# Four stacked graph layers on one core: one-hot tiles built without paired keys, and one of twelve builds moved from VectorE to ScalarE

## Chip, cores and metric

The kernel runs on one core of a Trainium2 chip. The metric is the time of one execution on the device in microseconds, as the median of repeated runs. Engines are written as in the profile: PE is TensorE's matmul, PEld its weight load, DVE is VectorE, ACT ScalarE, POOL GpSimd, SP SyncE.

## What is computed

A graph has N = 12500 nodes with 48 features and E = 200000 edges (`src`, `dst`, a weight and 16 attributes each), sorted by `dst`. Four layers follow each other, each as `x = layernorm(x + layer(x))`. The stage around the change serves the first one, ten hops of a weighted sum over the edges:

```python
def step(f, _):
    msg = f[src] * edge_weight[:, None]
    agg = jax.ops.segment_sum(msg, dst, num_segments=n)
    f = (1.0 - ALPHA) * agg + ALPHA * feat_0
    return (f, None)
out, _ = jax.lax.scan(step, feat, None, length=K)      # K = 10
```

The second layer is a three-layer perceptron on every edge with a mean over its target's edges. The third normalises by the degrees of both ends (the out-degree, `segment_sum(ones, src)`, comes out of the stage of the change). The fourth is a graph convolution with batch normalisation.

## The kernel before

Gather and scatter of the hops are matmuls with 0/1 matrices ("one-hots"). The nodes lie as 98 tiles of 128 (`NB` = 98). The edges are sorted once into `NGRP` = 25 groups; each group has 99 slot columns of 128 slots (`NSB` = 99), that is 98 by source tile and one for overflow. A slot holds two small numbers: the source's row within its tile (`lo_key`) and the row of the destination (`dst_key`), or -1 where it is empty.

The order of the work, with the stretch in which the profiled execution does it:

1. Loads, checks, ranks, and `place_slots()`'s first block, which puts the edges into their slots (to 1190 us).
2. **Decode** (lines 1014 to 1078, 1190 to 1247 us). SP and ACT move the planes with DMAs; then DVE splits the packed words in a chain of instructions, each of which waits for the one before. The last two (L1076, L1077) write both keys as bfloat16, each key twice side by side (`lo_pairs`, `dst_pairs`).
3. **Packing** (lines 1080 to 1159, 1247 to 1614 us), the stage of the change. A loop of 25 groups, each in `NBATCH` = 6 batches of 18, 16, 16, 16, 16, 16 source tiles (`NSRC`) and 18, 16, 16, 16, 16, 17 scatter tiles (`NTILE`).
4. Ten hops that read the packed matrices from DRAM, then the other layers (1614 us to the end).

In the packing stage every engine has its own instruction stream, and they meet at semaphores. For batch `b` of group `d`:

- DVE waits for `turned_done` of the batch two before, builds the source one-hots of the batch (L1106: 128 x 2048 comparisons for 16 tiles, 2304 for 18, 2176 for 17) into one of two buffers `hot_src`, then waits until the last group's DMA of this batch has landed (`sent[b]`) and builds the scatter one-hots (L1108) straight into `packed`. Both go through the helper `equal_pairs`, so the profile shows both as L183. In the last batch DVE also builds `hi_hot` (L1105).
- PE waits for the source one-hots and for a free PSUM buffer (`g_kept` of the batch two before). With each source tile as the stationary operand it makes a matmul against one column of ones (L1123, the out-degrees) and a transpose (L1128).
- ACT waits for the transposes and for `sent[b]`, then copies them from PSUM to float8 in `packed`, 1024 columns at a time (L1141).
- SP waits for ACT's and DVE's parts of the batch, in that order, and sends the batch to DRAM with one DMA (L1154). It takes the batches strictly in turn.

POOL does nothing in this stage. The helper of before, whose pairs let each key be read as two neighbouring elements:

```python
def equal_pairs(to, values, key_pairs):
    shape = [to.shape[0], to.shape[1], to.shape[2] // 2, 2]
    return nc.vector.tensor_tensor(to.rearrange("p k (h c) -> p k h c", c=2),
                                   values[:, 0:to.shape[2]].rearrange("p (h c) -> p h c", c=2).unsqueeze(1).broadcast_to(shape),
                                   key_pairs.unsqueeze(2).broadcast_to(shape), ALU.is_equal)
```

Of the kernel before, what the change touches and what calls it, by code (L numbers as in the profile page):

```python
# [9 lines left out]
P = 128  # L10
# [5 lines left out]
BF16 = mybir.dt.bfloat16  # L16
# [17 lines left out]
def build(nc, x, src, dst, edge_attr, edge_weight, W1, b1, W2, b2, W3, b3, L2_W, L2_b,  # L34
# [31 lines left out]
    with ctx:  # L66
# [109 lines left out]
        def onehots(to, which):  # L176

            return nc.vector.tensor_tensor(to, iota[:, 0:to.shape[2]].unsqueeze(1).broadcast_to(to.shape),
                                           which.unsqueeze(2).broadcast_to(to.shape), ALU.is_equal)

        def equal_pairs(to, values, key_pairs):
            shape = [to.shape[0], to.shape[1], to.shape[2] // 2, 2]
            return nc.vector.tensor_tensor(to.rearrange("p k (h c) -> p k h c", c=2),  # L183
                                           values[:, 0:to.shape[2]].rearrange("p (h c) -> p h c", c=2).unsqueeze(1).broadcast_to(shape),
                                           key_pairs.unsqueeze(2).broadcast_to(shape), ALU.is_equal)

        def slot_sems(name):
            return [sem(f"{name}{u}") for u in range(SLOTS)]
# [722 lines left out]
        def place_slots():  # L911
# [102 lines left out]
            plane = [part(9900 + i * SLOTW, SLOTW) for i in range(4)]  # L1014
            slots_v = slots.rearrange("p (d q s) -> p d q s", q=QB4, s=NSB)
            lo_key, dst_key = part(0, SLOTW), part(SLOTW, SLOTW)
            lo_pairs, dst_pairs = (part(at, SLOTW, BF16).rearrange("p (s c) -> p s c", c=2) for at in (14900, 17400))
            moved, m_zero, d_step = local("slots_moved"), local("slots_zeroed"), local("decode_step")
            with nc.Block() as block:
                def move(eng, v):  # L1020
                    n = 0
                    for q in range(QB4):
                        rows = slice(q * CAP, (q + 1) * CAP)
                        for h in range(2):
                            frm = slots_v[(v * 2 + h) * CAP:(v * 2 + h + 1) * CAP, :, :, :]
                            to = plane[v * 2 + h].rearrange("p (d s) -> p d s", s=NSB)[rows, :, :]
                            if h == 0:
                                eng.dma_start(to, frm[:, :, q, :]).then_inc(moved, 16)
                            elif q:
                                eng.dma_start(to, frm[:, :, q - 1, :]).then_inc(moved, 16)  # L1030
                            else:
                                eng.dma_start(to[:, 1:NGRP, :], frm[:, 0:NGRP - 1, QB4 - 1, :]).then_inc(moved, 16)

                @block.sync
                def _(sp):
                    sp.wait_ge(m_zero, 2)
                    move(sp, 0)

                @block.scalar
                def _(act):  # L1040
                    act.wait_ge(m_zero, 2)
                    move(act, 1)

                @block.vector
                def _(dve):
                    nc.vector.memset(plane[1][0:CAP, 0:NSB], 0.0).then_inc(m_zero, 1)
                    nc.vector.memset(plane[3][0:CAP, 0:NSB], 0.0).then_inc(m_zero, 1)
                    n = [0]

                    def link(ins):  # L1050
                        n[0] += 1
                        ins.then_inc(d_step, 1)
                        dve.wait_ge(d_step, n[0])

                    dve.wait_ge(moved, 16 * 4 * QB4)
                    a, src_n, dst_n = (plane[i].bitcast(I32) for i in (1, 2, 3))
                    filled = plane[0]
                    link(nc.vector.tensor_tensor(wslot[:, :], plane[2], plane[3], ALU.add))
                    link(nc.vector.tensor_tensor(plane[0], plane[0], plane[1], ALU.add))
                    link(nc.vector.tensor_copy(a, plane[0]))  # L1060
                    link(nc.vector.tensor_scalar(dst_n, a, 14, None, ALU.arith_shift_right))
                    link(nc.vector.tensor_copy(dst_key, dst_n))
                    link(nc.vector.tensor_scalar(src_n, a, P - 1, None, ALU.bitwise_and))
                    link(nc.vector.tensor_copy(lo_key, src_n))
                    link(nc.vector.tensor_scalar(filled, dst_key, 0.5, None, ALU.is_gt))

                    ov = [c.rearrange("p (d s) -> p d s", s=NSB)[:, :, NB] for c in (a, dst_n, lo_key)]
                    link(nc.vector.tensor_scalar(ov[1], ov[0], 16383, None, ALU.bitwise_and))
                    link(nc.vector.tensor_scalar(ov[1], ov[1], 7, None, ALU.arith_shift_right))
                    link(nc.vector.scalar_tensor_tensor(idx_ov[:, 0:NGRP], ov[2], float(NB), ov[1], ALU.mult, ALU.add))  # L1070
                    link(nc.vector.tensor_copy(idx_ov[:, NGRP:NGRP + 1], idx_ov[:, 0:1]))
                    link(nc.vector.tensor_copy(part(28900 + P, NGRP), ov[1]))
                    link(nc.vector.scalar_tensor_tensor(lo_key, lo_key, 1.0, filled, ALU.add, ALU.mult))
                    link(nc.vector.tensor_scalar(lo_key, lo_key, -1.0, None, ALU.add))
                    link(nc.vector.tensor_scalar(dst_key, dst_key, -1.0, None, ALU.add))
                    link(nc.vector.tensor_copy(lo_pairs, lo_key.unsqueeze(2).broadcast_to([P, SLOTW, 2])))  # L1076
                    link(nc.vector.tensor_copy(dst_pairs, dst_key.unsqueeze(2).broadcast_to([P, SLOTW, 2])))  # L1077
            clear([moved, m_zero, d_step])

            packed = part(4950, ROW_COLS)  # L1080
# [5 lines left out]
            hi_hot = part(28900 + 2 * P, NB // 2 + 1, BF16)[:, 0:NB]  # L1086
            deg_zero = local("degrees_zeroed")
            sent_seen, both_seen = (local(f"pack_{n}") for n in ("sent_seen", "both_seen"))

            def src_tiles(b):  # L1090
                return hot_src[b % 2][:, 0:NTILE[b] * P].rearrange("p (t e) -> p t e", e=P)

            def s_part(b):
                return packed[:, BATCH_AT[b] + G_COLS[b]:BATCH_AT[b] + BATCH_COLS[b]].bitcast(BF16)
# [1 line left out]
            with nc.Block() as block:  # L1096
                @block.vector
                def _(dve):
                    nc.vector.memset(degrees, 0.0).then_inc(deg_zero, 1)
                    with dve.Fori(0, NGRP) as d:  # L1100
                        for b in range(NBATCH):
                            at = bass.ds(d * NSB + FIRST_TILE[b], NTILE[b])
                            dve.wait_ge(turned_done, d * NBATCH + (b + 1))
                            if NTILE[b] > NSRC[b]:
                                nc.vector.tensor_scalar(hi_hot, iota[:, 0:NB], hi_key[:, bass.ds(d, 1)], None, ALU.is_equal)  # L1105
                            equal_pairs(src_tiles(b), iota_b, lo_pairs[:, at, :]).then_inc(src_hot, 1)  # L1106
                            dve.wait_ge(sent[b], d * 16 + 16)
                            equal_pairs(s_part(b).rearrange("p (t e) -> p t e", e=P), iota_b, dst_pairs[:, at, :]).then_inc(s_hot, 1)  # L1108
                    dve.wait_ge(turned_done, NGRP * NBATCH + 2)
                    nc.vector.tensor_copy(outdeg[:, :], degrees)  # L1110

                @block.tensor
                def _(pe):
# [3 lines left out]
                    with pe.Fori(0, NGRP) as d:  # L1117
                        for b in range(NBATCH):
                            pe.wait_ge(src_hot, d * NBATCH + (b + 1))
                            pe.wait_ge(g_kept, d * NBATCH + (b + 1))  # L1120
                            for i in range(NSRC[b]):
                                s = FIRST_TILE[b] + i
                                nc.tensor.matmul(degrees[:, s:s + 1], src_tiles(b)[:, i, :], ones_b[:, 0:1], start=False, stop=True,  # L1123
                                                 skip_group_check=True)
                            if NTILE[b] > NSRC[b]:
                                nc.tensor.matmul(degrees, src_tiles(b)[:, NSRC[b], :], hi_hot, start=False, stop=True, skip_group_check=True)
                            for i in range(NSRC[b]):
                                m = nc.tensor.transpose(turned[b % 2][:, i * P:(i + 1) * P], src_tiles(b)[:, i, :], ident_b[:, :])  # L1128
                            m.then_inc(turned_done, 1)

                @block.scalar
                def _(act):
                    with act.Fori(0, NGRP) as d:
                        for b in range(NBATCH):
                            act.wait_ge(turned_done, d * NBATCH + (b + 3))
# [3 lines left out]
                            for i in range(0, NSRC[b], 8):  # L1139
                                n = min(8, NSRC[b] - i)  # L1140
                                m = nc.scalar.copy(g_part[:, i * P:(i + n) * P], turned[b % 2][:, i * P:(i + n) * P], saturate=True)  # L1141
                            m.then_inc(g_kept, 1)

                @block.sync
                def _(sp):
                    for b in range(NBATCH):
                        sp.sem_inc(sent[b], 16)
                    with sp.Fori(0, NGRP) as d:
                        for b in range(NBATCH):
                            sp.wait_ge(g_kept, d * NBATCH + (b + 3))  # L1150
                            sp.sem_inc(both_seen, 1)
                            sp.wait_ge(s_hot, d * NBATCH + (b + 1))
                            sp.sem_inc(both_seen, 1)
                            sp.dma_start(gs[bass.ds(d * P, P), BATCH_AT[b]:BATCH_AT[b] + BATCH_COLS[b]],  # L1154
                                         packed[:, BATCH_AT[b]:BATCH_AT[b] + BATCH_COLS[b]]).then_inc(sent[b], 16)
                    for b in range(NBATCH):
                        sp.wait_ge(sent[b], 16 * NGRP + 16)
            clear([deg_zero, sent_seen, both_seen, src_hot, turned_done, g_kept, s_hot, *sent])
            held.close()

        group_sums = sb("group_sums", [P, QB4 * 3 * D])
# [1078 lines left out]
```

## Time and profile before

| | |
|---|---|
| runs | 8504.20, 8498.27, 8493.72 us; median 8498.27 |
| profiled execution | 8504.2 us, its span 8502.4 us |
| decode, 1190 to 1247 us | DVE busy 31.4 us |
| packing, 1247 to 1614 us | 367 us: DVE busy 356.7, ACT 323.6, PE 275.1, PEld 254.1, POOL 0 |
| hops and later layers, from 1614 us | 6888 us |

The span runs from the first to the last instruction; 1.8 us of the execution lie outside of it. Busy time is the time in which an engine has at least one instruction in work; instructions that overlap count once.

### The profile page before, as it was taken

How to read it: one execution, taken by the hardware profiler on the slowest of the kernel's cores; microseconds unless marked ns; L12 is line 12 of the kernel's file. 1: busy time of each engine (PE TensorE's matmuls, PEld its weight loads, DVE VectorE, ACT ScalarE, POOL GpSimd, SP SyncE). 2: the span in 40 equal slices, each digit the busy share in tenths (PEclk: the TensorE clock that was granted, in tenths of full speed). 3: DMA queues.
4: the chain of work that ended last, by engine and by line, in shares of the span. 5: the costliest groups of instructions: out<-in, count | busy, mean ns of one | idle time of the engine just before them, and what ended most of it. 6: DMA issues, size and time to landing. Idle time of an engine off the chain costs nothing. (4 is left out here: it accounts for less than half of the span.)

```text
span 8502.4 us, 563250 instructions
## 1 busy us (share of the span) xinstructions
PE 7352.8 (86%) x228719; PEld 6229.5 (73%) x228719; DVE 6425.4 (76%) x13063; ACT 3909.7 (46%) x8667; POOL 5527.7 (65%) x5869
## 2 busy tenths in 40 slices
PE   4967747799999999999999999599999999959794
PEld 3856647799999999999999998254544545449794
DVE  5779979888888888888888888444444444478787
ACT  1229969644444444444444444244444444424242
POOL 2530000288888888888888877577777777638383
PEclk9999987799999999999999999799999999979797
DMA  5210028899999999999999998332333223259495
GB/s 80 92 51 0 0 55 339 308 339 340 340 338 340 339 339 338 339 341 340 340 340 338 340 337 306 92 82 76 78 80 79 77 77 82 56 184 340 159 339 162
DMA packets 833483, 1832.18 MB, mean 215 GB/s; under 512 B 245310, under 2 KB 306774, under 8 KB 831838
## 3 DMA queue, kind: packets, MB, share of 16 engines
q1 hardware_dynamic: 752974, 1777.08, 59.1%
q0 software_dynamic: 59776, 46.03, 4.7%
q10 hardware_dynamic: 20624, 7.81, 0.5%
q8 instruction: 46, 0.75, 0.0%
q14 instruction: 63, 0.52, 0.0%
HBM read 1667.67 MB, written 157.79 MB: 215 GB/s over the span
## 5 line engine op out<-in xcount | busy, mean ns | idle before, releaser
L1461 PE MATMUL banks<-arena 128*128 128x48 bf16 x58800 | 2349.7, 183 | 4.8 <-issue 4.8
L1461 PEld LDWEIGHTS banks<-arena 128*128 128x128 fp8e4 x58800 | 2267.5, 95 | 5.3 <-issue 5.2
L1427 DVE TENSOR_TENSOR banks<-banks,wslot 128x384 f32<-128x384 f32 (+1 forms) x3600 | 1986.8, 569 | 334.8 <-PE banks L1461 297.2
L1361 POOL TENSOR_TENSOR arena<-arena 128x768 bf16<-128x768 f32 (+2 forms) x1200 | 1839.0, 1541 | 417.1 <-DVE arena L1431 408.9
L1293 ACT CAST arena<-banks 128x384 bf16<-128x384 f32 (+1 forms) x2400 | 1180.7, 494 | 1866.1 <-DVE banks L1427 1619.1
L1461 PE MATMUL banks<-xc,arena 128*128 128x48 bf16 x24500 | 1941.1, 184 | 58.1 <-DVEq L1440 11.4
L1461 PEld LDWEIGHTS banks<-xc,arena 128*128 128x128 fp8e4 x24500 | 1862.4, 95 | 160.9 <-issue 100.7
L1743 POOL DMA_INDIRECT f<-node_table,idx x1568 | 1552.7, 990 | 557.6 <-issue 465.3
L1431 DVE TENSOR_TENSOR arena<-banks,arena 128x384 f32<-128x384 f32 (+1 forms) x2400 | 1351.0, 575 | 95.0 <-ACT arena L1293 1.8
L1475 PE MATMUL banks<-arena 32*128 32x144 bf16 x80400 | 1372.8, 222 | 22.9 <-issue 14.7
L1475 PEld LDWEIGHTS banks<-arena 32*128 32x128 bf16 x80400 | 1259.4, 93 | 50.4 <-issue 19.2
L1841 DVE TENSOR_TENSOR arena<-banks,arena 128x384 f32<-128x384 f32 x196 | 109.3, 558 | 904.5 <-ACT arena L1762 904.5
L1377 POOL COPY idx_now<-idx_ov 128x1 int32<-128x1 int32 x3 | 2.9, 979 | 1183.0 <-POOLq L1517 1063.6
L1900 PE MATMUL banks<-arena 128*48 128x512 f32 x784 | 451.1, 660 | 252.1 <-DMA f<-node_table,idx 252.1
L1009 PE MATMUL banks<-arena 128*128 128x99 f32 x3136 | 395.8, 280 | 175.4 <-ACT arena L939 112.6
L1009 PEld LDWEIGHTS banks<-arena 128*128 128x128 f32 x3136 | 366.7, 192 | 204.4 <-DVE arena L969 107.3
L939 ACT ACTIVATE arena<-arena 128x64 f32<-128x64 bf16 x1568 | 491.6, 397 | 52.9 <-ACT arena L932 40.8
L1461 PE MATMUL banks<-f,arena 128*128 128x48 bf16 x4900 | 392.4, 184 | 110.8 <-DVEq L1440 94.0
L1900 PEld LDWEIGHTS banks<-arena 128*48 128x48 f32 x784 | 67.6, 127 | 565.0 <-issue 328.4
L1777 ACT COPY arena<-banks 128x512 f32<-128x512 f32 x392 | 229.9, 587 | 543.1 <-PE banks L1902 543.1
L1461 PEld LDWEIGHTS banks<-f,arena 128*128 128x128 fp8e4 x4900 | 376.5, 96 | 130.8 <-issue 118.9
L1361 POOL TENSOR_TENSOR src_lo<-src_lo 128x768 bf16<-128x768 f32 x300 | 443.8, 1479 | 32.3 <-DVE src_lo L1431 32.2
(380 smaller groups left out, 13007.0 us busy)
## 6 DMA issues: line engine op xcount, KB each, us to landing
arena<-onehots SPq DMA_DIRECT2D x1200, 512.0 KB, 5.1
arena<-onehots SPq DMA_DIRECT2D x1500, 256.0 KB, 5.2
arena<-onehots SPq DMA_DIRECT2D x300, 576.0 KB, 5.8
arena<-onehots SPq DMA_DIRECT2D x300, 544.0 KB, 5.4
arena<-in_dst SPq DMA_DIRECT2D x195, 512.0 KB
arena<-onehots SPq DMA_DIRECT2D x300, 288.0 KB
onehots<-arena SPq DMA_DIRECT2D x100, 768.0 KB, 3.5
arena<-key_rows SPq DMA_DIRECT2D x196, 196.0 KB
```

The lines of the kernel that those rows point to most:

```text
L939: m = nc.scalar.activation(values[u][:, k, v, :], by_row[u][:, :, k], ACT.Copy, scale=value_now[:, u, j:j + 1])
L1009: m = nc.tensor.matmul(banks[:, u, 0:NSB], values[u][:, k, :, :].rearrange("p v n -> p (v n)"), by_tile[u][:, k, :], start=k == 0, stop=k ...
L1293: nc.scalar.copy(mp_high[b][:, tiles, :], bank).then_inc(top_done, 1)
L1361: nc.gpsimd.tensor_tensor(mp_low[b], mp_rest[b], mp_mid[b], ALU.subtract).then_inc(lo_done[b], 1)
L1427: nc.vector.tensor_tensor(bank, bank, w, ALU.mult).then_inc(m_done, 1)
L1431: nc.vector.tensor_tensor(mp_rest[b][:, tiles, :], bank, mp_high[b][:, tiles, :], ALU.subtract).then_inc(r_done[b], 1)
L1461: m = nc.tensor.matmul(to, g_ring[b][:, i * P:(i + 1) * P], x_part, start=c == 0, stop=c == 2)
L1475: m = nc.tensor.matmul(banks[:, 4 + q, 0:3 * D], s_ring[b][rows, i * P:(i + 1) * P], mp_b[b][rows, i, :], start=b == 0 and i == 0, stop=b ...
L1743: pool.indirect_dma_start(out=rows[:, u, k, 0:D], out_offset=None, in_=table, in_offset=bass.IndirectOffsetOnAxis(ap=idx[:, u, k:k + 1], a ...
L1777: nc.scalar.copy(rowsT[:, now, :], psT2[now]).then_inc(rowsT_ready, 1)
L1841: nc.vector.tensor_tensor(rest[:, r, :, :], psM, parts[:, w, :, 0:D], ALU.subtract).then_inc(rest_ready, 1)
L1900: nc.tensor.matmul(psT2[now][HC2:HC2 + D, :], xwin[:, u, :], hotT[:, now, :], start=True, stop=True, skip_group_check=True)
```

## The change

- **Layout of the source one-hots.** `src_tiles(b)` puts the tile number innermost: element (e, t) lies at `e * NTILE[b] + t`, so that the 128 columns of one tile are 16 to 18 elements (32 to 36 bytes) apart. DVE builds them with `by_tile_inner`: a prepared table `count_rep` (each of 0..127, 18 times) against the keys of the batch, read as a run of 16 to 18 neighbours, again and again. PE reads its stationary tiles with that step.
- **Scatter one-hots.** Their layout stays. They are built with `by_tile_outer`, in which one key is read 128 times in a row. The keys are stored once (`lo_b`, `dst_b`).
- **Scatter one-hots of the last batch** (`ACT_B` = 5, 17 tiles) leave DVE. ACT makes them in two steps: 17 instructions `far = |key - iota|` of 128 columns with the key as a per-partition bias (three behind the copies of each of the first five batches, two in the last), and at the end of the group one `relu(1 - far)` of 2176 columns into `packed`. The 17 keys come as float32 from a POOL copy per group (`key_now`), which waits for the last group's Relu; ACT waits for it in batch 0.
- **Waits.** ACT waits for its own `s_far` ahead of the Relu. SP sends batch 5 when the Relu is done, by `s_hot_a`.
- **Decode.** The two doubling casts become two plain casts and one copy that fills `count_rep`.

```diff
-            lo_pairs, dst_pairs = (part(at, SLOTW, BF16).rearrange("p (s c) -> p s c", c=2) for at in (14900, 17400))
+            lo_b, dst_b = (part(at, SLOTW // 2 + 1, BF16)[:, 0:SLOTW] for at in (20000, 21300))
+            count_rep = part(22600, P * max(NTILE) // 2, BF16).rearrange("p (e t) -> p e t", t=max(NTILE))
...
-                    link(nc.vector.tensor_copy(lo_pairs, lo_key.unsqueeze(2).broadcast_to([P, SLOTW, 2])))
-                    link(nc.vector.tensor_copy(dst_pairs, dst_key.unsqueeze(2).broadcast_to([P, SLOTW, 2])))
+                    link(nc.vector.tensor_copy(lo_b, lo_key))
+                    link(nc.vector.tensor_copy(dst_b, dst_key))
+                    link(nc.vector.tensor_copy(count_rep, iota_b[:, 0:P].unsqueeze(2).broadcast_to([P, P, max(NTILE)])))
...
             def src_tiles(b):
-                return hot_src[b % 2][:, 0:NTILE[b] * P].rearrange("p (t e) -> p t e", e=P)
+                return hot_src[b % 2][:, 0:NTILE[b] * P].rearrange("p (e t) -> p e t", t=NTILE[b])
+
+            def by_tile_inner(to, keys):
+                return nc.vector.tensor_tensor(to, count_rep[:, :, 0:to.shape[2]], keys.unsqueeze(1).broadcast_to(to.shape), ALU.is_equal)
+
+            def by_tile_outer(to, keys):
+                shape = [P, keys.shape[1], P]
+                return nc.vector.tensor_tensor(to.rearrange("p (t e) -> p t e", e=P), iota_b[:, 0:P].unsqueeze(1).broadcast_to(shape),
+                                               keys.unsqueeze(2).broadcast_to(shape), ALU.is_equal)
...
-                            equal_pairs(src_tiles(b), iota_b, lo_pairs[:, at, :]).then_inc(src_hot, 1)
-                            dve.wait_ge(sent[b], d * 16 + 16)
-                            equal_pairs(s_part(b).rearrange("p (t e) -> p t e", e=P), iota_b, dst_pairs[:, at, :]).then_inc(s_hot, 1)
+                            by_tile_inner(src_tiles(b), lo_b[:, at]).then_inc(src_hot, 1)
+                            if b != ACT_B:
+                                dve.wait_ge(sent[b], d * 16 + 16)
+                                by_tile_outer(s_part(b), dst_b[:, at]).then_inc(s_hot, 1)
...
-                                nc.tensor.matmul(degrees[:, s:s + 1], src_tiles(b)[:, i, :], ones_b[:, 0:1], start=False, stop=True,
+                                nc.tensor.matmul(degrees[:, s:s + 1], src_tiles(b)[:, :, i], ones_b[:, 0:1], start=False, stop=True,
                                                  skip_group_check=True)
...
-                                m = nc.tensor.transpose(turned[b % 2][:, i * P:(i + 1) * P], src_tiles(b)[:, i, :], ident_b[:, :])
+                                m = nc.tensor.transpose(turned[b % 2][:, i * P:(i + 1) * P], src_tiles(b)[:, :, i], ident_b[:, :])
...
                             m.then_inc(g_kept, 1)
+                            if b == 0:
+                                act.wait_ge(key_ready, d + 1)
+                                act.sem_inc(sent_seen, 1)
+                            for i in range(b * 3, min(b * 3 + 3, NTILE[ACT_B])):
+                                m = nc.scalar.activation(far[:, i * P:(i + 1) * P], iota_b[:, 0:P], ACT.Abs, bias=key_now[:, i:i + 1], scale=-1.0)
+                            m.then_inc(s_far, 1)
+                        act.wait_ge(s_far, d * NBATCH + NBATCH)
+                        act.sem_inc(sent_seen, 1)
+                        nc.scalar.activation(s_part(ACT_B), far, ACT.Relu, bias=1.0, scale=-1.0).then_inc(s_hot_a, 1)
+
+                @block.gpsimd
+                def _(pool):
+                    with pool.Fori(0, NGRP) as d:
+                        pool.wait_ge(s_hot_a, d + 1)
+                        pool.sem_inc(key_asked, 1)
+                        nc.gpsimd.tensor_copy(key_now, dst_key[:, bass.ds(d * NSB + FIRST_TILE[ACT_B], NTILE[ACT_B])]).then_inc(key_ready, 1)
...
-                            sp.wait_ge(s_hot, d * NBATCH + (b + 1))
+                            if b == ACT_B:
+                                sp.wait_ge(s_hot_a, d + 2)
+                            else:
+                                sp.wait_ge(s_hot, d * (NBATCH - 1) + (b + 1))
```

## Rows read from the trace of the kernel before

**Rows 1.** Stretches: length, busy time and instructions by engine, PE clock, DMA.

```profile
core 0: us, PE busy (x) PEld busy (x) DVE busy (x) ACT busy (x) POOL busy (x), PEclk, DMA share, GB/s
1247.00:1614.00 367.00, 275.08 (x4925) 254.12 (x4925) 356.71 (x327) 323.56 (x350) 0.00 (x0) 0.78 0.81 330
1300.00:1500.00 200.00, 152.98 (x2757) 141.17 (x2754) 198.96 (x182) 181.26 (x197) 0.00 (x0) 0.79 0.83 340
```

**Rows 2.** Groups by shape, packing stage: busy us, mean ns, idle before.

```profile
L183 DVE TENSOR_TENSOR arena<-iota_b,arena 128x2048 bf16<-128x2048 bf16 x200 | 229.9, 1217 | 1.8 <-PE banks L1128 1.6
L183 DVE TENSOR_TENSOR arena<-iota_b,arena 128x2304 bf16<-128x2304 bf16 x50 | 65.5, 1350 | 0.2 <-PEq L1114 0.2
L183 DVE TENSOR_TENSOR arena<-iota_b,arena 128x2176 bf16<-128x2176 bf16 x50 | 62.1, 1283 | 0.0
L1141 ACT ACTIVATE arena<-banks 128x1024 fp8e4<-128x1024 bf16 x300 | 287.7, 1027 | 24.3 <-PE banks L1128 23.3
L1141 ACT ACTIVATE arena<-banks 128x256 fp8e4<-128x256 bf16 x25 | 9.8, 390 | 0.0
L1141 ACT ACT_TABLE_LOAD x25 | 32.1, 1283 | 83.6 <-PE banks L1128 83.0
```

**Rows 3.** Timeline of the packing stage: start, us, engine, instructions.

```profile
1251.92 1.28 ACT L1141 ACT_TABLE_LOAD   x1 [73.39 <-PE banks L1128]
...
1329.64 7.52 ACT L1141 ACTIVATE arena<-banks 128x1024 fp8e4<-128x1024 bf16 x8 [0.74 <-PE banks L1128]
...
1608.01 1.94 ACT L1141 ACTIVATE arena<-banks 128x1024 fp8e4<-128x1024 bf16 x2 [0.21 <-PE banks L1128]
```

**Rows 4.** DVE groups by shape, whole span: reads of 2-byte and 4-byte operands.

```profile
L947 DVE TENSOR_TENSOR arena<-arena 128x512 bf16<-128x512 bf16 x196 | 82.0, 418 | 0.0
L976 DVE COPY arena<-iota_b 128x512 bf16<-128x512 bf16 x1 | 0.4, 428 | 0.3 <-DVEq L973 0.3
L442 DVE COPY arena<-iota_b 128x784 bf16<-128x784 bf16 x1 | 0.6, 568 | 0.0
L444 DVE COPY arena<-tri_b 128x1024 bf16<-128x1024 bf16 x2 | 0.9, 426 | 0.1
L960 DVE TENSOR_TENSOR arena<-iota,arena 128x792 f32<-128x792 f32 x196 | 190.8, 974 | 0.0
L1058 DVE TENSOR_TENSOR wslot<-arena 128x2475 f32<-128x2475 f32 x1 | 2.7, 2739 | 32.1 <-DMA arena<-arena 32.1
```

**Rows 5.** ACT groups by shape, whole span: operands per partition, long rows, tables.

```profile
L939 ACT ACTIVATE arena<-arena 128x64 f32<-128x64 bf16 x1568 | 491.6, 397 | 52.9 <-ACT arena L932 40.8 <-DVE arena L947 12.1
L1579 ACT ACTIVATE arena<-xc 128x4704 f32<-128x4704 f32 x3 | 12.4, 4122 | 93.0 <-DVE xc L1568 93.0
L1579 ACT ACT_TABLE_LOAD x1 | 1.3, 1283 | 26.8 <-PEq L1533 26.8
L1581 ACT ACT_TABLE_LOAD x1 | 1.3, 1283 | 0.0
```

**Rows 6.** Timeline of ACT while the edges are placed.

```profile
702.03 2.21 ACT L939 ACTIVATE arena<-arena 128x64 f32<-128x64 bf16 x7 [0.21 <-ACT arena L932]
```

**Rows 7.** DVE's casts in the decode chain.

```profile
L1076 DVE CAST arena<-arena 128x4950 bf16<-128x4950 f32 x1 | 5.3, 5310 | 0.0
L1077 DVE CAST arena<-arena 128x4950 bf16<-128x4950 f32 x1 | 5.3, 5308 | 0.0
L1064 DVE CAST arena<-arena 128x2475 f32<-128x2475 int32 x1 | 1.4, 1448 | 0.0
```

**Rows 8.** POOL: a copy of one column with its address in a register.

```profile
L1377 POOL COPY idx_now<-idx_ov 128x1 int32<-128x1 int32 x3 | 2.9, 979 | 1183.0 <-POOLq L1517 1063.6 <-POOLq L174 119.4
```

**Rows 9.** Timeline of PE: stationary tiles in one run, then (L545) 16 bytes apart.

```profile
1331.72 0.54 PE L1123 MATMUL banks<-ones_b,arena 128*128 128x1 bf16 x16 [0.38 <-ACT arena L1141]
...
1332.12 1.05 PE L1128 MATMUL banks<-ident_b,arena 128*128 128x128 bf16 x16
...
1341.84 1.87 PE L1128 MATMUL banks<-ident_b,arena 128*128 128x128 bf16 x16
...
300.25 1.68 PE L545 MATMUL banks<-arena 128*98 128x130 bf16 x8
```

**Rows 10.** PE and weight-load groups by shape for the same lines.

```profile
L545 PE MATMUL banks<-arena 128*98 128x130 bf16 x1568 | 329.1, 391 | 36.2 <-DVE arena L509 36.2
L1128 PEld LDWEIGHTS banks<-ident_b,arena 128*128 128x128 bf16 x2450 | 188.2, 119 | 0.0
L545 PEld LDWEIGHTS banks<-arena 128*98 128x98 bf16 x1568 | 296.7, 273 | 36.9 <-DVE arena L509 36.9
```

More of the change, by code:

```diff
@@ L179, in onehots @@
                                            which.unsqueeze(2).broadcast_to(to.shape), ALU.is_equal)
[L181 to L185, printed above, removed]
         def slot_sems(name):
@@ L1088, in place_slots @@
             sent_seen, both_seen = (local(f"pack_{n}") for n in ("sent_seen", "both_seen"))
-            def src_tiles(b):
-                return hot_src[b % 2][:, 0:NTILE[b] * P].rearrange("p (t e) -> p t e", e=P)
+            ACT_B = NBATCH - 1
+            ACT_TILES = slice(FIRST_TILE[ACT_B], FIRST_TILE[ACT_B] + NTILE[ACT_B])
+            key_now = part(28700, NTILE[ACT_B])
+            far = part(23800, NTILE[ACT_B] * P // 2, BF16)
+            key_asked, key_ready, s_far, s_hot_a = (local(f"pack_{n}") for n in ("key_asked", "key_ready", "s_far", "s_hot_a"))
+            def src_tiles(b):
+                return hot_src[b % 2][:, 0:NTILE[b] * P].rearrange("p (e t) -> p e t", t=NTILE[b])
[5 more added lines that the diff above has]
+                                               keys.unsqueeze(2).broadcast_to(shape), ALU.is_equal)
             def s_part(b):
@@ L1122, in _ @@
                                 s = FIRST_TILE[b] + i
-                                nc.tensor.matmul(degrees[:, s:s + 1], src_tiles(b)[:, i, :], ones_b[:, 0:1], start=False, stop=True,
+                                nc.tensor.matmul(degrees[:, s:s + 1], src_tiles(b)[:, :, i], ones_b[:, 0:1], start=False, stop=True,
                                                  skip_group_check=True)
                             if NTILE[b] > NSRC[b]:
-                                nc.tensor.matmul(degrees, src_tiles(b)[:, NSRC[b], :], hi_hot, start=False, stop=True, skip_group_check=True)
+                                nc.tensor.matmul(degrees, src_tiles(b)[:, :, NSRC[b]], hi_hot, start=False, stop=True, skip_group_check=True)
                             for i in range(NSRC[b]):
-                                m = nc.tensor.transpose(turned[b % 2][:, i * P:(i + 1) * P], src_tiles(b)[:, i, :], ident_b[:, :])
+                                m = nc.tensor.transpose(turned[b % 2][:, i * P:(i + 1) * P], src_tiles(b)[:, :, i], ident_b[:, :])
                             m.then_inc(turned_done, 1)
@@ L1132, in _ @@
                 def _(act):
+                    act.sem_inc(s_hot_a, 1)
                     with act.Fori(0, NGRP) as d:
@@ L1157, in _ @@
                         sp.wait_ge(sent[b], 16 * NGRP + 16)
-            clear([deg_zero, sent_seen, both_seen, src_hot, turned_done, g_kept, s_hot, *sent])
+            clear([key_asked, key_ready, s_far, s_hot_a, deg_zero, sent_seen, both_seen, src_hot, turned_done, g_kept, s_hot, *sent])
             held.close()
```

## The prediction

> **What bounds the kernel now.** I read the busy times by stretch first. The reader is to see that the 367 us of the packing stage have one engine that is all but full: in 200 us from its middle DVE is busy for 199.0, ACT for 181.3, PE for 153.0, and the DMA engines for 0.83 of the time [rows 1]. Next the groups by shape of that stage: DVE's 300 comparisons have almost no idle time ahead of them (2.0 us in all), ACT's copies wait 24.3 us for PE's transposes, and ACT loads its function table once in each of the 25 groups, 1.28 us each [rows 2]. So DVE sets the pace, and each group takes 356.7 / 25 = 14.27 us. The second point matters more here: ACT is busy for 323.6 / 25 = 12.94 us of each group, so only 1.3 us per group are free on it. The other stages (6888 us from 1614 us on) run the same instructions on the same data before and after; the change can reach them only by a shift.
>
> **What the change does, part by part.**
>
> *DVE, source one-hots.* The new form reads keys in runs of 16 to 18 neighbours, again and again. L947 has this form with runs of 8: 512 elements in 418 ns. Between it and today's comparison lie 1536 elements and 1217 - 418 = 799 ns, 0.52 ns each, so both work at two elements per cycle of one rate; where nothing is paired, L960 and L1058 give (2739 - 974) / (2475 - 792) = 1.05 ns [rows 2, 4]. I take no change: 1.35, 4 x 1.22, 1.28 us. If the odd run of 17 lost the pairing, that would be +1.1 us per group.
>
> *DVE, scatter one-hots.* One key is read 128 times running. No two-operand instruction of before does that with 2-byte data. The copies show what it does to pairing: L444 (a row of neighbours repeated) moves 1024 elements in 426 ns, but L976 and L442, which read each element 8 times, take 428 ns for 512 and 568 for 784, half the rate [rows 4]. A copy that loses pairing has another way left to two elements per cycle; a comparison of two tensors went from 1.05 to 0.52 ns by pairing alone. So I take the unpaired rate: 2048 elements cost 974 + 1256 x 1.05 = 2.29 us instead of 1.22 (+1.07, four times), 2304 cost 2.56 instead of 1.35 (+1.21). The other end is no change. The Trainium skill, "Vector Engine (DVE) Microarchitecture Reference", section on performance modes, speaks against the change in the same way: one element read 16 times as an operand of a two-source 2-byte instruction ran at one element per cycle. By that rule, as by the rows, DVE comes to the sum below; without it DVE would need 13.0 us.
>
> *DVE, sum.* 14.27 - 1.24 (62.1 us / 50, the scatter build of batch 5 that leaves) + 4 x 1.07 + 1.21 = 18.5 us per group. The other end is 13.0.
>
> *ACT, 17 Abs.* The nearest row is L939, 64 columns with an operand per partition: seven of them take 2.21 us, and one alone 0.397, so they start (2.21 - 0.40) / 6 = 0.302 us apart [rows 5, 6]. Per column ACT needs (1027 - 390) / 768 = 0.83 ns [rows 2]. 64 more columns make it 0.302 + 0.053 = 0.355 us, and 17 x 0.355 = 6.0 us. The low end is the spacing of the copies, 7.52 / 8 = 0.94 for 1024 columns [rows 3], less 896 x 0.83 ns: 0.20 us, 3.3 us in all. The high end is no overlap, 0.45 us, 7.7 in all. The Trainium skill, "ScalarE: Activation LUTs", section on what a table load costs, gives an ACTIVATE with a per-partition operand about 280 ns + 0.833 ns a column, with 93 ns of overlap between neighbours. As an estimate that is 0.29 us per Abs, 5.0 us per group and about 8643 us for the kernel; but for 64 columns it gives 333 ns where the trace has 397, so I keep the row's 0.355.
>
> *ACT, Relu.* L1579 does 4704 columns from SBUF in 4122 ns [rows 5]; 2528 fewer columns are 2.10 us less, so 2.02 us (1.8 of it is the columns alone). Ahead of it stands a wait for ACT's own last Abs, 0.21 us as in [rows 6]. A table load per group is there already; I take none more.
>
> *ACT, sum.* 12.94 + 6.0 + 2.0 + 0.2 = 21.2 us per group, ends 18.4 and 23.1. It passes DVE's 18.5, so ACT becomes the bound. What covered ACT's copies until now, DVE's own 14.27 us, does not cover this. I add 0.2 us for gaps: in batches 1 to 4 ACT (copies 1.9 + three Abs 1.1 = 3.0 us) is faster than DVE (3.5 us) and could run out of work, in batches 5 and 0 it is the slower one; the two buffers of source one-hots and the two of transposes carry most of that. So 21.4 us.
>
> *POOL, SP, PE.* The key copy costs about 1 us [rows 8] and starts when the Relu ends, while ACT next has a table load and 2.2 us of copies, 3.5 us; it stays hidden as long as it takes less. Behind ACT's wait for it stand only its own Abs. SP stands at batch 5 until the Relu, and batch 0 of the next group is behind it; ACT needs that DMA a group later, so it is late for nobody. 4 more semaphores are cleared at the end, once. PE makes 197 stationary loads per group (98 tiles twice, and the overflow tile); I take their spacing as it was, and the time that PE idles more may leave it at the lower clock, where 16 transposes take 1.87 us instead of 1.05 [rows 9]. Even so a batch takes 2.5 us against ACT's 3.0.
>
> *Decode.* Out: 5.31 + 5.31 us. In: two casts of 2475 elements, 1.45 each [rows 7], and a fill of 2304 elements; from L976 and L442, 0.515 ns per element, 0.57 + 1520 x 0.515 ns = 1.35 us [rows 4]. That is -6.4 us, all on the path, as each waits for the one before.
>
> *Total.* The stage of before is 25 groups plus a lead of 4.9 us to ACT's first table load and a tail of 4 us behind its last copy [rows 3]. After: 25 x 21.4 + 9 = 544 us against 367, +177; with the decode +171. From the profiled execution's 8504.2 us that gives 8675; the median of the runs is 6 us lower, so I name 8670.
>
> **Rivals.**
>
> *A: ACT's Abs are cheap and DVE sets the pace.* At 0.20 us per Abs ACT needs 18.4 and DVE 18.5: 25 x 18.5 + 9 = 472, +105 - 6, so 8600, or 8620 with some coupling. For it: copies do overlap that well. Against it: L939 does not. 0.12.
>
> *B: PE becomes the bound through its strided stationary tiles.* L545 is the only line whose stationary elements lie apart (16 bytes). Eight of them take 1.68 us, (1.68 - 0.39) / 7 = 0.185 us apart, and its weight load takes 273 ns; with tiles in one run PE starts a transpose every 0.055 us (0.11 at the lower clock) and L1123 every 0.025, the load taking 119 ns [rows 9, 10]. Were all 197 loads to take 0.185 us, a group would need 36.4 us: +552 - 6, so 9045; scaled from 98 to 128 columns 47.6 us, 9325. It decides once loads are more than 21.4 / 197 = 0.109 us apart. Against it: L545 also differs in having 98 columns, not 128, and nothing in the trace parts the two. The Trainium skill, "TensorE: Matmul & The Clock Gate", section on weight-path modes, says the fast weight load is on for full 128-column, non-float32 weights, packed or strided, for steps up to 1,024 elements. By that rule B does not happen and the sum stays at 8670; L545 with 98 columns would be the slow kind. No row here has 128 strided columns. 0.13.
>
> *C: Abs or Relu needs another function table than the float8 copy.* Then ACT loads at each turn, 12 instead of 1 per group: 11 x 1.28 = 14.1 us, +353, so about 9025. Against it: L1579 and L1581 (square and root) each load once for three uses [rows 5], so one table serves both. 0.04.
>
> *D, the other side: faster.* If a key read 128 times still pairs, DVE falls to 13.0 us, and if ACT's new work fits below 14.3 us, the kernel gains up to 25 x 1.24 + 6 = 37 us, so 8461. ACT would have to do 18 instructions in 1.3 us; the columns of the Relu alone are 1.8 us. DMA would stop it early too, at a share of 0.83. 0.02.
>
> *E: none of it shows*, the added work falling into gaps: 8498. 0.01.
>
> **How the numbers follow.** The forecast (ACT bound, 20.5 to 23.5 us per group) has 0.68, its own range is 8645 to 8720. The range for 8 in 10 takes in A and the high end of ACT's costs with some room for gaps: 8595 to 8735, and leaves out B, C, D and E (0.20). A measurement here tells about 0.2%, 17 us, from no change. Faster by more has 0.02 (D), within it 0.01, slower 0.97.
>
> **What the profile will show.** Packing about 540 us long, ACT busy for some 98% of its middle and DVE for about 86%; L183 gone, source builds still about 1.22 us, scatter builds 2.29 us for 2048; Abs starts 0.355 us apart; one Relu per group of 2.0 us; one table load per group; PE's transposes 0.055 to 0.11 us apart; everything from the hops on unchanged, 6888 us. I am wrong if loads of strided tiles exceed 0.109 us (B), if table loads come to more than 25 (C), or if ACT waits for the key copy.

## Result and profile after

| | before | changed |
|---|---|---|
| median of 4 runs each | 8498.88 us | 8639.32 us |
| ratio, 95% interval | | 1.0162, 1.0148 to 1.0176 |
| decode until DVE's first packing instruction | 1247.4 us | 1241.5 us |
| first load of the hops | 1615.6 us | 1750.9 us |

The kernel became 1.6% slower. 8670 was forecast, in a range from 8595 to 8735. First the stretches, as in [rows 1] (length, busy time by engine, PE clock, DMA).

```profile
core 0: us, PE busy (x) PEld busy (x) DVE busy (x) ACT busy (x) POOL busy (x), PEclk, DMA share, GB/s
1241.00:1750.00 509.00, 421.03 (x4925) 411.06 (x4925) 476.33 (x302) 489.55 (x800) 22.48 (x25) 0.50 0.58 238
1300.00:1500.00 200.00, 170.82 (x2007) 167.32 (x2004) 193.28 (x123) 198.49 (x327) 7.05 (x10) 0.50 0.60 247
```

Packing takes 509 us instead of 367, and ACT is now the full engine: 198.5 of 200 us. DVE is close behind with 193.3. The groups of the stage, to be held against [rows 2] and [rows 9, 10]:

```profile
L1152 ACT ACTIVATE arena<-banks 128x1024 fp8e4<-128x1024 bf16 x300 | 293.7, 1048 | 1.9 <-PE banks L1138 1.4
L1138 PE MATMUL banks<-ident_b,arena 128*128 128x128 bf16 x2450 | 290.9, 312 | 0.0
L1099 DVE TENSOR_TENSOR arena<-iota_b,arena 128x2048 bf16<-128x2048 bf16 x100 | 228.2, 2282 | 0.0
L1133 PE MATMUL banks<-ones_b,arena 128*128 128x1 bf16 x2450 | 171.9, 200 | 137.8 <-ACT arena L1152 73.6 <-DVE arena L1095 64.2
L1158 ACT ACTIVATE arena<-iota_b,arena 128x128 bf16<-128x128 bf16 x425 | 145.3, 434 | 3.1 <-POOL arena L1169 3.1
L1095 DVE TENSOR_TENSOR arena<-arena 128x2048 bf16<-128x2048 bf16 x100 | 128.3, 1283 | 5.9 <-PE banks L1138 5.9
L1162 ACT ACTIVATE arena<-arena 128x2176 bf16<-128x2176 bf16 x25 | 50.5, 2020 | 3.1
L1152 ACT ACT_TABLE_LOAD x25 | 32.1, 1283 | 68.4 <-PE banks L1138 68.0
```

ACT's copies wait for PE for 1.9 us in the whole stage, where they waited 24.3. A scatter build of DVE (L1099) takes 2.28 us. PE's degree matmuls (L1133) are twice as busy as before (85.4 us then). One group on ACT's timeline:

```profile
1705.23 1.28 ACT L1152 ACT_TABLE_LOAD   x1
1706.52 2.21 ACT L1152 ACTIVATE arena<-banks 128x1024 fp8e4<-128x1024 bf16 x3
1708.61 0.99 ACT L1158 ACTIVATE arena<-iota_b,arena 128x128 bf16<-128x128 bf16 x3
1709.48 1.95 ACT L1152 ACTIVATE arena<-banks 128x1024 fp8e4<-128x1024 bf16 x2
...
1722.02 0.76 ACT L1158 ACTIVATE arena<-iota_b,arena 128x128 bf16<-128x128 bf16 x2
1722.91 2.02 ACT L1162 ACTIVATE arena<-arena 128x2176 bf16<-128x2176 bf16 x1
1724.95 1.28 ACT L1152 ACT_TABLE_LOAD   x1
```

From table load to table load a group takes 19.72 us, and no wait for another engine shows in it. Before, the mean over the 25 table loads was 14.33 us, so this is 5.39 x 25 = 135 us. The first two groups are longer than the others (21.6 and 22.9 us), which adds 5, and the decode takes off 5.9. That makes 134 of the 135 us by which the first load of the hops moved. The span grew by 138; the 3 us left lie behind the stage and are less than the spread of one kernel's runs.

### The profile page after: what moved, and what is told of

Read it like the earlier page. It is cut to its first block and busy times, and to the rows that moved or that the text cites. A ratio compares the mean times of both kernels' runs of the same rounds, so it can differ in the third digit from the quotient of the medians.

```text
span 8640.6 us, 563982 instructions
## 1 busy us (share of the span) xinstructions
PE 7490.3 (87%) x228719; PEld 6386.0 (74%) x228719; DVE 6536.9 (76%) x13039; ACT 4071.0 (47%) x9117; POOL 5548.3 (64%) x5894
## 5 line engine op out<-in xcount | busy, mean ns | idle before, releaser
L1169 POOL COPY arena<-arena 128x17 f32 x25 | 22.5, 899 | 1151.3 <-ACTq L1143 689.9
```

## Experiments

The period is the time between the same instruction of two groups, late in the stage; where groups take turns it is their mean. The full engine is the one that is busy for nearly all of the stage's middle. All times are medians, and each ratio is taken beside runs of the kernel before on the same chip. Those medians differ by up to 6 us, so a difference between two rows of the table is good to some us only.

| run | time, us | period, us | full engine |
|---|---|---|---|
| before | 8498.9 to 8504.8 | 14.3 | DVE |
| changed | 8639.3 | 19.72 | ACT |
| e1: changed, no offload | 8668.1 | 21.2 | DVE |
| e2: before + layout | 8586.6 | 17.86 | PE |
| e3: before + offload | 8637.5 | 19.72 | ACT |
| e4: changed, table once | 8707.4 | 22.6 | none; ACT waits for POOL |
| e5: e4, keys copied by ACT | 8616.5 | 19.1 | DVE |
| e6: before, one build left out | 8485.2 | 13.65 | none (DVE 192.1, ACT 188.0 of 200) |
| e9: before + unpaired keys | 8658.9 | 20.80 | DVE |
| e10: e6, table once | 8477.0 | 13.04 | DVE |
| e12: before, pairs in two steps | 8499.2 | 14.3 | DVE |

**The three parts of the change one by one.** e3 is the kernel before with only the scatter builds of batch 5 moved to ACT. On DVE the edit is this; ACT's, POOL's and SP's parts are those of the changed kernel:

```diff
                             equal_pairs(src_tiles(b), iota_b, lo_pairs[:, at, :]).then_inc(src_hot, 1)
+                            if b == ACT_B:
+                                continue
                             dve.wait_ge(sent[b], d * 16 + 16)
```

> The kernel before (paired keys, tiles in one run) with only the scatter one-hots of batch 5 moved to ACT, with POOL's key copy. Theory (ACT's 19.7 us per group are the whole of the loss): DVE falls to about 13.1 us per group, ACT takes 19.7, and the kernel comes to that of the changed one plus its longer decode, 8640 + 6 = 8646 us. Rival (the loss comes from DVE's unpaired scatter builds or from PE's strided loads): about 8500 us or less, since DVE has one build fewer.

Measured 8637.5 us, ratio 1.0161 (1.0144 to 1.0178), with the period of the changed kernel:

```profile
1567.55 1.28 ACT L1148 ACT_TABLE_LOAD   x1
1587.27 1.28 ACT L1148 ACT_TABLE_LOAD   x1
```

Its middle:

```profile
1300.00:1500.00 200.00, 142.83 (x2004) 128.43 (x2002) 136.80 (x123) 198.48 (x326) 8.84 (x10) 0.53 0.60 247
```

DVE was busy for only 136.8 of 200 us there. So ACT's share alone makes the whole loss. The layout and the unpaired keys cost nothing more in the changed kernel, since DVE and PE still finish their shorter work while ACT does its own. What they cost when ACT is not the longest, e9 and e2 show. e9 changes only the keys of the scatter builds, with a plain cast for `dst_b` in the decode:

```diff
-                            equal_pairs(s_part(b).rearrange("p (t e) -> p t e", e=P), iota_b, dst_pairs[:, at, :]).then_inc(s_hot, 1)
+                            by_tile_outer(s_part(b), dst_b[:, at]).then_inc(s_hot, 1)
```

> The kernel before with one edit: the scatter one-hots read each key 128 times in a row instead of in pairs; source one-hots, layout and engines as before. Theory (a comparison that reads one key again and again makes 1 element in 1.04 ns, half the rate, and DVE sets the pace): each of six builds grows by 1.07 to 1.20 us, 6.7 us per group, so 14.3 + 6.7 = 21.0 us, 25 x 6.7 = 168 us more, less 3.9 us in the decode: about 8665 us, the same as e1, since there PE's strided loads are hidden behind DVE. Rival (the strided layout had a part in e1's 8668): clearly less than 8660.

8658.9 us, ratio 1.0185 (1.0169 to 1.0200). In the groups of e9 paired and unpaired comparisons of the same size stand side by side:

```profile
L1096 DVE TENSOR_TENSOR arena<-iota_b,arena 128x2048 bf16<-128x2048 bf16 x100 | 228.4, 2284 | 0.0
L183 DVE TENSOR_TENSOR arena<-iota_b,arena 128x2048 bf16<-128x2048 bf16 x100 | 121.9, 1219 | 0.0
```

A key read 128 times in a row costs 1.87 times as much. e2 changes only the layout of the source one-hots, with the build and the part of the decode that go with it:

```diff
-                return hot_src[b % 2][:, 0:NTILE[b] * P].rearrange("p (t e) -> p t e", e=P)
+                return hot_src[b % 2][:, 0:NTILE[b] * P].rearrange("p (e t) -> p e t", t=NTILE[b])
...
-                                nc.tensor.matmul(degrees[:, s:s + 1], src_tiles(b)[:, i, :], ones_b[:, 0:1], start=False, stop=True,
+                                nc.tensor.matmul(degrees[:, s:s + 1], src_tiles(b)[:, :, i], ones_b[:, 0:1], start=False, stop=True,
```

> The kernel before with only the source one-hots laid out tile-innermost (built against the prepared table, loaded by PE with a step of 32 to 36 bytes); paired keys stay for the scatter one-hots, nothing goes to ACT or POOL. Theory (strided loads are slower, but hidden in the changed kernel behind ACT's 19.7 us): in the changed kernel's trace 16 degree matmuls take 1.13 us and 16 transposes 1.90 at the 1.2 GHz level, 3.0 us per 16 tiles, so 18.2 us per group; without cover PE would set the pace at the lower level, 25 x 18.5 + 8 = 470 us, about 8600 us in all. At the 2.4 GHz level, if the degree matmuls keep their 0.06 us and the transposes fall to 0.06, PE needs 12 us and the time is that of before, 8496 (the decode is 2.5 us shorter). Rival (stationary tiles with a step cost nothing in themselves, only the clock level was low): DVE stays the bound, 8496.

8586.6 us, ratio 1.0099 (1.0082 to 1.0115). Its middle and PE's timeline:

```profile
1300.00:1500.00 200.00, 187.23 (x2211) 184.80 (x2209) 169.87 (x147) 146.36 (x157) 0.00 (x0) 0.50 0.67 272
```

```profile
1402.70 1.12 PE L1129 MATMUL banks<-ones_b,arena 128*128 128x1 bf16 x16
1403.68 1.91 PE L1134 MATMUL banks<-ident_b,arena 128*128 128x128 bf16 x16
```

PE sets the pace. 16 degree matmuls whose tiles have their columns 32 bytes apart take 1.12 us where they took 0.54, and the 16 transposes stay at 1.9 us, the 1.2 GHz level, where before many took 1.05 [rows 9]. PE's busy time in degree matmuls grew from 85 to 171 us, that in transposes from 215 to 291. The first of the two is the step itself: in e9, at the same level, 16 degree matmuls on tiles in one run take 0.58 us:

```profile
1401.76 0.58 PE L1129 MATMUL banks<-ones_b,arena 128*128 128x1 bf16 x16 [1.03 <-DVE arena L183]
1402.20 1.87 PE L1134 MATMUL banks<-ident_b,arena 128*128 128x128 bf16 x16
```

The second is the clock level. How the loss divides between the two is open, as no run has tiles with a step at the 2.4 GHz level.

e1 takes the offload out of the changed kernel (ACT's and POOL's parts of it go too):

```diff
-                            if b != ACT_B:
-                                dve.wait_ge(sent[b], d * 16 + 16)
-                                by_tile_outer(s_part(b), dst_b[:, at]).then_inc(s_hot, 1)
+                            dve.wait_ge(sent[b], d * 16 + 16)
+                            by_tile_outer(s_part(b), dst_b[:, at]).then_inc(s_hot, 1)
```

> The changed kernel, but DVE builds the scatter one-hots of batch 5 too; ACT's Abs and Relu and POOL's key copy are gone. Theory (ACT sets the pace of the changed kernel with 19.7 us per group, and DVE, with slow scatter builds, is close behind): DVE now has about 18.8 + 2.4 = 21.2 us per group, ACT is back at 12.9, so the stage takes 25 x 21.2 + 7 = 537 us instead of the changed kernel's 505, and the kernel about 8672 us: slower than the changed kernel. Rival (the offload is the whole loss, the layout and the unpaired keys cost nothing that shows): back to about 8493 us. Rival (PE's strided loads set the pace): no different from the changed kernel, 8640.

8668.1 us, ratio 1.0195 (1.0178 to 1.0213). With unpaired keys the offload is worth 25 to 29 us, with paired ones (e3 against before) it costs 135. e1 lies some 10 us above e9: the source builds of the new layout take 1.28 us instead of 1.22, which is 0.4 us per group.

**ACT's table load, and a surprise on POOL.** e4 loads the table once:

```diff
+                    nc.scalar.copy(part(29700, 8, FP8), iota_b[:, 0:32], saturate=True)
                     with act.Fori(0, NGRP) as d:
```

> The changed kernel with one small float8 copy of 32 columns ahead of ACT's loop, so that the function table is loaded once and not in each of the 25 groups. Theory (ACT sets the pace, DVE is the next with 18.7 to 19.0 us per group): ACT falls from 19.7 to 18.4 us, DVE takes over, and 25 x 0.8 = 20 us are gained of the 32 that ACT gains: about 8620 us. Rival (ACT is the bound with nothing close behind): all 32 us, 8608. Rival (DVE or PE sets the pace already): no change, 8639.

The table loads were gone, and the kernel took 8707.4 us, ratio 1.024 (1.0223 to 1.0257): some 65 us more than the changed kernel. Neither the theory nor a rival had that. The waits, then POOL, then ACT and DVE on the timeline:

```profile
ACT arena L1159 <- POOL arena L1170: 95.7, 12, 8.0
```

```profile
1404.11 9.70 POOL L1170 COPY arena<-arena 128x17 f32 x1 [18.38 <-ACT arena L1163]
1430.50 0.50 POOL L1170 COPY arena<-arena 128x17 f32 x1 [16.68 <-ACT arena L1163]
1449.38 9.70 POOL L1170 COPY arena<-arena 128x17 f32 x1 [18.38 <-ACT arena L1163]
```

```profile
1404.54 2.27 DVE L1099 TENSOR_TENSOR arena<-iota_b,arena 128x2048 bf16<-128x2048 bf16 x1
...
1411.48 2.28 DVE L1099 TENSOR_TENSOR arena<-iota_b,arena 128x2048 bf16<-128x2048 bf16 x1
1413.94 0.98 ACT L1159 ACTIVATE arena<-iota_b,arena 128x128 bf16<-128x128 bf16 x3 [7.97 <-POOL arena L1170]
...
1419.93 0.28 DVE L1114 TENSOR_SCALAR arena<-iota,arena 128x98 bf16<-128x98 f32 x1 [6.17 <-PE banks L1138]
```

In every second group the copy of 17 keys, which else takes 0.5 us, lasts 9.7. It ends at 1413.81, 0.05 us after DVE's last comparison (1411.48 + 2.28 = 1413.76); from the start of the copy until then DVE had run without a gap, and five comparisons had started. ACT waits 8 us for it, PE for ACT, and DVE for PE. e5 keeps the single table load and lets ACT copy the keys:

```diff
-                                act.wait_ge(key_ready, d + 1)
+                                nc.scalar.copy(key_now, dst_key[:, bass.ds(d * NSB + FIRST_TILE[ACT_B], NTILE[ACT_B])]).then_inc(key_ready, 1)
+                                act.wait_ge(key_ready, d + 1)
```

> The changed kernel with the table loaded once ahead of the loop (as in e4), and with the copy of the 17 keys done by ACT itself, after the three copies of batch 0; POOL does nothing. Theory (in e4 the POOL copy was held up for 9.7 us in every second group while DVE's comparisons ran without a gap, and ACT waited about 8 us for it; nothing else was wrong): ACT needs 19.7 - 1.3 + 0.4 for the copy and the wait = 18.8 us per group, DVE 18.8, with some coupling 19.1, so about 25 x 0.6 = 15 us below the changed kernel: 8624 us. Rival (e4 is slow because the missing table load changes the order of the engines otherwise): near e4's 8707 us.

8616.5 us, ratio 1.0134 (1.0117 to 1.0151). Its middle:

```profile
1300.00:1500.00 200.00, 179.29 (x2060) 171.87 (x2059) 198.18 (x126) 192.82 (x336) 0.00 (x0) 0.50 0.62 251
```

So the POOL copy was what made e4 slow. The table load takes 1.3 us off ACT, its own copy of the keys puts some 0.3 back, and the period falls by 0.6 us, after which DVE is in the way.

**The mis-sized Abs.** e7, e8 and e11 serve to measure the spacing of Abs alone. Their Abs covers 64 of the 128 columns, so e7 and e11 leave out half of batch 5's scatter one-hots, and e8, which writes elsewhere, all of them:

```diff
-far[:, i * P:(i + 1) * P], iota_b[:, 0:P], ACT.Abs
+far[:, i * P:i * P + P // 2], iota_b[:, 0:P // 2], ACT.Abs                  # e7
+part(14900 + i * P // 2, P // 2), iota_b[:, 0:P // 2], ACT.Abs             # e8
+far[:, i * P:i * P + P // 2], count_rep[:, 0:P // 2, 0], ACT.Abs            # e11
```

> The changed kernel with each of the 17 Abs on 64 of its 128 columns (the other half keeps a constant, so half of batch 5's scatter one-hots are left out). The forecast took 0.302 us between instructions of 64 columns from L939 and added 64 columns' time; the changed kernel showed 0.293 us for 128 columns. Theory (the spacing is a fixed 0.19 us plus the columns): 0.24 us between starts here, so L939 had something else in it, 5 x 17 x ... in all 0.9 us less per group, about 8617 us. Rival (about 0.29 to 0.30 us is a floor for an instruction with a per-partition operand, whatever its columns up to 128): still 0.29 us, 8640 us.

> As e7, but each Abs of 64 columns writes float32 to a place of its own instead of bfloat16, as L939 does (the one-hots of batch 5 that follow from it are left out). Theory (L939's 0.302 us come from its float32 output): 0.30 us between starts here where e7 has 0.24. Rival (the type of the output costs nothing): the spacing of e7.

> As e7 (Abs on 64 columns, half of batch 5's scatter one-hots left out), but each Abs reads its 64 numbers 36 bytes apart instead of in one run. L939 of the kernel before reads its input 16 bytes apart and needed 0.302 us between starts and 0.397 us for one; e7 with a run needed 0.24 and 0.35. Theory (the distance of the elements is what made L939 slow): about 0.30 us between starts and 0.40 for one. Rival (it was something else, such as Copy with a scale per partition): as e7.

e7, then e8, then e11, three Abs in a row:

```profile
1419.21 0.82 ACT L1159 ACTIVATE arena<-iota_b,arena 128x64 bf16<-128x64 bf16 x3
```

```profile
1418.12 0.82 ACT L1159 ACTIVATE arena<-iota_b,arena 128x64 f32<-128x64 bf16 x3
```

```profile
1422.00 1.06 ACT L1159 ACTIVATE arena<-arena 128x64 bf16<-128x64 bf16 x3
```

One Abs takes 0.35 us in e7 and e8, so they start 0.24 us apart; in e11 one takes 0.445 and they start (1.06 - 0.445) / 2 = 0.31 apart. The float32 output costs nothing. Elements 36 bytes apart cost 0.07 us per 64, and with them the spacing is about L939's 0.302; L939's own step of 16 bytes and its Copy with a scale were not tried by themselves. The times, 8647.8, 8652.7 and 8660.7, are single runs. e7's is no shorter than the changed kernel's, against the expected 8617: the periods of its middle are 19.6 us, with DVE busy for 194.4 and ACT for 194.3 of 200, and two waits for POOL add 10.4 us in all. What holds the period there was not tested.

**How much room there was.** e6 leaves batch 5's scatter one-hots out of the kernel before, e10 also loads the table once:

```diff
+                            if b == NBATCH - 1:
+                                continue
                             dve.wait_ge(sent[b], d * 16 + 16)
```

> The kernel before with the scatter one-hots of batch 5 left out (zeros stand there; the edges of 17 of 99 slot columns are lost in the first layer). It shows the most that taking this build from DVE can bring with ACT as it was. Theory (DVE sets the pace, 14.27 us per group, and falls to 13.0, ACT stands at 12.9): the period falls to about 13.2, 25 x 1.1 = 27 us gained, 8473 us; the DMA then moves 4.85 MB per 13.2 us, 367 GB/s. Rival (the DMA writes of one-hots, 340 GB/s before, are at their limit already): no change, 8500 us.

> As e6 (batch 5's scatter one-hots left out, zeros in their place), with the table loaded once ahead of the loop. In e6 the period was 13.66 us, of which ACT was busy 12.9 and waited 0.74 for PE. Theory (e6 was held by ACT, not by the DMA writes): ACT falls to 11.7 us, DVE with 13.0 to 13.1 us sets the pace, 25 x 0.55 = 14 us less than e6, about 8472 us, and the DMA moves 370 GB/s. Rival (the writes are the limit at about 355 GB/s): no change from e6, 8485 us.

e6: 8485.2 us, ratio 0.9981 (0.9971 to 0.9991); e10: 8477.0, ratio 0.9967 (0.9955 to 0.9979). e6's middle, then e10's:

```profile
1300.00:1500.00 200.00, 149.58 (x2913) 138.83 (x2912) 192.06 (x177) 188.04 (x205) 0.00 (x0) 0.88 0.87 356
```

```profile
1300.00:1500.00 200.00, 156.38 (x3000) 144.19 (x2997) 199.41 (x185) 176.69 (x198) 0.00 (x0) 0.85 0.90 368
```

Even work that vanishes brings 0.2%, and with the table loads 0.3%; the writes were not at their limit, as they rose to 368 GB/s. e12 is a try at a faster version, in the decode:

```diff
-                    link(nc.vector.tensor_copy(lo_pairs, lo_key.unsqueeze(2).broadcast_to([P, SLOTW, 2])))
-                    link(nc.vector.tensor_copy(dst_pairs, dst_key.unsqueeze(2).broadcast_to([P, SLOTW, 2])))
+                    for i in range(2):
+                        link(nc.vector.tensor_copy(lo_pairs[:, :, i], lo_key))
+                        link(nc.vector.tensor_copy(dst_pairs[:, :, i], dst_key))
```

> The kernel before, with each doubling cast of 4950 elements (5.31 us) replaced by two casts of 2475 elements that write every other place. A try at a faster version, since nothing in the packing stage offers more than a few us. Theory (writes with a step keep the rate of the casts that take 1.45 us): 4 x 1.48 instead of 2 x 5.35 us, the decode 4.8 us shorter, 8497 us, 0.06% and at the edge of what the times can show; the trace shows it. Rival (writes with a step run at one element per cycle): 4 x 2.7 = 10.9 us, no change.

The median is 8499.2 us against 8504.8, ratio 0.9997 (0.9988 to 1.0006): no difference that the times show. In its trace a cast that writes every other place takes 1.54 to 1.61 us:

```profile
1237.08 1.61 DVE L1077 CAST arena<-arena 128x2475 bf16<-128x2475 f32 x1
1238.72 1.54 DVE L1078 CAST arena<-arena 128x2475 bf16<-128x2475 f32 x1
```

Four of them make 6.3 us instead of 10.6. No version that does the whole work was found to beat the kernel before by more than its noise.

## Why the prediction was right, and where its sum was off

- **ACT becomes the bound: right.** It is full in the changed kernel, and e3 gets the whole loss from ACT's part alone.
- **The size: within the wide range only.** 8639 lies in 8595 to 8735, but 6 us below the 8645 to 8720 that the ACT-bound forecast had as its own, and 19.7 us per group lie below its 20.5 to 23.5. The result stands between the forecast and rival A.
- **ACT's sum: 1.7 us per group too high** (21.4 against 19.7), 42 us in 25 groups. Against that the forecast had nothing for the first two groups, which took 5 us more, and some 6 us more came from the ends of the stage, the decode and behind the stage; so 31 us are left between 8670 and 8639. Three terms made the sum too high. First, the 17 Abs start 0.29 us apart, (0.99 - 0.41) / 2, not 0.355, which is 1.1 us per group. The row that the price was taken from, L939 [rows 5, 6], reads with a step, and e11 shows what a step costs. Second, 12.94 us for the table load and copies was ACT's busy time with gaps behind the copies; where work follows at once they overlap, and 1.29 + 2.09 + 5 x 1.81 = 12.4 us are left. Third, the 0.2 us for gaps did not come. The high end of this sum is 22.8 by its own terms (12.94 + 7.7 + 2.0 + 0.2), not 23.1.
- **The other price for Abs.** The estimate of 0.29 us from the Trainium skill ("ScalarE: Activation LUTs", what a table load costs) was the better one. With 64 columns in a run, as in e7, one took 350 ns where the page gives 333. That the 8643 us worked out from it lie 4 us from the measured time is in part luck, as the sum kept the other two terms that were too high and lacked the longer first groups.
- **The Relu** (2.02 us), one table load per group, and no table switch at Abs or Relu (rival C): as forecast.
- **DVE: 18.5 us forecast, 19.0 measured** (476.3 / 25). The scatter builds are right to 0.01 us (2.28, and 2.55 for 2304). The source builds were taken as unchanged, and became 0.07 us longer. With ACT shorter and DVE longer than forecast, DVE was busy for 97% of the middle and not 86%: the two bounds lay 0.7 us apart and not 2.9, which is why e5 gained so little.
- **The decode**: -5.9 us against -6.4.
- **PE's strided tiles (rival B)** did not set the pace, but the step that took their spacing "as it was" failed: degree matmuls start (1.12 - 0.20) / 15 = 0.061 us apart, where tiles in one run need 0.44 / 16 = 0.028 at the same clock level (e9). A batch takes PE 2.68 us (e2) and not 2.5, and once ACT is not the longest that is a loss of 84 us. The spacing stays far below the 0.185 us of L545. That fits the rule that the fast load holds for full tiles of 128 columns, packed or with a step of up to 1,024 elements ("TensorE: Matmul & The Clock Gate" of the Trainium skill, weight-path modes), as L545 has 98 columns. The step still doubled the interval here.
- **POOL's copy: hidden, as forecast, but by luck.** It took 0.2 to 0.9 us in all but one group of the changed kernel, and 6.2 us in that one, where ACT waited 3.1 us for it. This is the third of the prediction's own signs of being wrong; it came once, and the sum had no price for it. e4 shows what a small shift does.
- **Rival D, faster**: it had no room, as e6 gets only to 8485 with the whole of batch 5's builds left out.

## What to carry to other kernels

Before moving work to a helper engine, subtract its busy time from the period: here 1.3 us were free and 7 us were moved. An instruction that replaces an efficient one has to be priced by its access pattern, and by a row with the same pattern; here the chosen row, whose input has a step, priced the instruction a fifth too high. A part that costs nothing in one combination (the layout, the POOL copy) can cost 1% once another engine no longer takes longer than it does, so undo parts one at a time before keeping any.

## What the runs showed beyond expectation

- A POOL copy of 17 columns can be held for 9.7 us while DVE runs comparisons of two SBUF tensors without a gap (e4, 12 groups of 25), though one comparison after another ends meanwhile. In 12 others it took 0.5 us and ended just behind the boundary of two comparisons. What decides between the two is open.
- PE stayed at the 1.2 GHz level while busy for 94% of the time (e2), where before it was granted 0.79 of full speed at a busy share of 76% [rows 1].
- The recorded clock need not show in the time. In a stretch whose code is unchanged it reads 1.00 in the kernel before, in e1 and in e4, and 0.50 in the changed kernel and in e2, e3, e5, e6 and e9. PE is busy for 186.4 to 186.6 us of 200 in each, and in the changed kernel 8 matmuls take 1.68 us, as L545 in [rows 9]. So the level in the packing stage is read from the spacing of the transposes as well (0.11 us). The first two lines are of the stretches, before and changed, the third of PE's timeline in the changed kernel.

```profile
200.00:400.00 200.00, 186.52 (x2191) 178.03 (x2192) 144.00 (x276) 55.38 (x366) 105.90 (x275) 1.00 0.28 92
200.00:400.00 200.00, 186.57 (x2195) 178.09 (x2195) 143.88 (x276) 54.99 (x364) 105.94 (x276) 0.50 0.28 92
```

```profile
299.93 1.68 PE L539 MATMUL banks<-arena 128*98 128x130 bf16 x8
```
